# Image statistics aggregated pair by pair of strips, in a windowed attention kernel

## The diff under test

`stats` now holds one group's records. At the end of each step with k = 3, 7, 11, 15 one pair of strips (48 numbers per partition) is aggregated to mean and variance, and two one-column products write them, as a record of (count, mean, variance times count), into `pairs`. The image's aggregation reads these 16 records (48 numbers) in place of 128 (768 numbers). The group mean becomes a group sum whose divisor is folded into later operations; the write back across the groups is a `tensor_reduce` over an axis of one, and products and differences of single columns that were `tensor_tensor` become `tensor_scalar` with a column as scalar. The slot of the small chain behind the maximum is dropped; the slots behind the statistics are kept where no statistics are taken. The loop over the first image's later groups is unrolled.

```diff
-        stats = sb("stats", [P, NS, CHUNKS, 6])
+        stats = sb("stats", [P, STRIPS, CHUNKS, 6])
+        pair_moments = sb("pair_moments", [P, 2])
+
+        pairs = sb("pairs", [P, NS // 2, 3])
...
-                    yield from chain(nc.vector.tensor_tensor(dst, dst, newton[:, :], ALU.mult), base)
-
-            def group_mean(dst, src, base):
+                    yield from chain(nc.vector.tensor_scalar(dst, newton[:, :], dst, None, ALU.mult), base)
+
+            def group_sum(dst, src, base):
 
                 yield from chain(nc.vector.transpose(blocks[:, :], src[:, :]), base)
                 yield from chain(nc.vector.tensor_reduce(bsum[:, :],
                                                          blocks[:, :].rearrange("p (a b) -> p a b", b=GN_GROUP),
                                                          AX.X, ALU.add), base)
-                yield from chain(nc.vector.tensor_scalar(bmean[:, :].rearrange("p (a b) -> p a b", b=GN_GROUP),
-                                                         bsum[:, :].unsqueeze(2).to_broadcast(
-                                                             [P, BLK // GN_GROUP, GN_GROUP]),
-                                                         1.0 / GN_GROUP, None, ALU.mult), base)
-                yield from chain(nc.vector.transpose(dst[:, :], bmean[:, :]), base)
-
-            def take_stats(g, j, strip, chunks):
+                yield from chain(nc.vector.tensor_reduce(bwide[:, :].rearrange("p (a b) -> p a b", b=GN_GROUP),
+                                                         bsum[:, :].unsqueeze(2).unsqueeze(3).to_broadcast(
+                                                             [P, BLK // GN_GROUP, GN_GROUP, 1]),
+                                                         AX.X, ALU.add), base)
+                yield from chain(nc.vector.transpose(dst[:, :], bwide[:, :]), base)
+
+            def take_stats(g, j, chunks):
 
                 for c in chunks:
                     slot = j % STAT_RING
                     if c == 0:
                         dve.wait_ge(st_loaded[slot], 16 * (2 * (g - 1) + j // STAT_RING + 1))
-                    ins = nc.vector.bn_stats(stats[:, strip, c, :], st[slot][:, c * QCOL:(c + 1) * QCOL])
+                    ins = nc.vector.bn_stats(stats[:, j, c, :], st[slot][:, c * QCOL:(c + 1) * QCOL])
                     if c == CHUNKS - 1:
                         ins.then_inc(st_used[slot], 1)
 
+            def pair_has_stats(g, q):
+                for j in (2 * q, 2 * q + 1):
+                    dve.wait_ge(st_used[j % STAT_RING], 2 * (g - 1) + j // STAT_RING + 1)
+                pair_is_free(g, q)
+
+            def pair_is_free(g, q):
+
+                dve.wait_ge(pair_kept, 2 * (STRIPS // 2 * g + q) + 1)
+
+            def take_pair(g, t, q):
+
+                nc.vector.bn_aggr(pair_moments[:, :],
+                                  stats[:, 2 * q:2 * q + 2, :, :].rearrange("p s c v -> p (s c v)")).then_inc(pair_done, 1)
+                dve.wait_ge(pair_done, STRIPS // 2 * g + q + 1)
+                nc.vector.tensor_scalar(pairs[:, STRIPS // 2 * t + q, 1:2], pair_moments[:, 0:1], 1.0, None,
+                                        ALU.mult).then_inc(pair_kept, 1)
+                nc.vector.tensor_scalar(pairs[:, STRIPS // 2 * t + q, 2:3], pair_moments[:, 1:2], float(2 * COLS), None,
+                                        ALU.mult).then_inc(pair_kept, 1)
+
             def group_statistics(b, base):
 
 
-                for j in range(STAT_RING):
-                    dve.wait_ge(st_used[j], 2 * (TG * (b + 1) - 1))
+                dve.wait_ge(pair_kept, NS * (b + 1) + 1)
                 nc.vector.memset(spread[:, :], 0.0)
-
-                link(nc.vector.bn_aggr(moments[:, 0:2], stats[:, :, :, :].rearrange("p s c v -> p (s c v)")), base)
-                yield from group_mean(gmoments, moments, base)
-                yield from chain(nc.vector.tensor_tensor(newton[:, :], moments[:, 0:1], gmoments[:, 0:1],
-                                                         ALU.subtract), base)
-                yield from chain(nc.vector.tensor_tensor(spread[:, 0:1], newton[:, :], newton[:, :], ALU.mult), base)
-                yield from group_mean(gspread, spread, base)
-                yield from chain(nc.vector.scalar_tensor_tensor(gvar[:, :], gmoments[:, 1:2], GN_EPS, gspread[:, 0:1],
-                                                                ALU.add, ALU.add), base)
+                link(nc.vector.bn_aggr(moments[:, 0:2], pairs[:, :, :].rearrange("p s v -> p (s v)")), base)
+                yield from group_sum(gmoments, moments, base)
+                yield from chain(nc.vector.tensor_scalar(newton[:, :], gmoments[:, 0:1], -1.0 / GN_GROUP, moments[:, 0:1],
+                                                         ALU.mult, ALU.add), base)
+                yield from chain(nc.vector.tensor_scalar(spread[:, 0:1], newton[:, :], newton[:, :], GN_EPS,
+                                                         ALU.mult, ALU.add), base)
+                yield from group_sum(gspread, spread, base)
+                yield from chain(nc.vector.tensor_scalar(gvar[:, :], gmoments[:, 1:2], gspread[:, 0:1],
+                                                         1.0 / GN_GROUP, ALU.add, ALU.mult), base)
                 yield from reciprocal_root(root[:, :], gvar[:, :], base)
...
             def scale_shift(dst, signal, base):
-
                 yield from chain(nc.vector.tensor_copy(dst[:, 0:1], root[:, :]), base)
-                nc.vector.tensor_scalar(dst[:, 1:2], gmoments[:, 0:1], root[:, :], -1.0,
+                nc.vector.tensor_scalar(dst[:, 1:2], gmoments[:, 0:1], root[:, :], -1.0 / GN_GROUP,
                                         ALU.mult, ALU.mult).then_inc(signal, 1)
...
-            def step(g, k, last=False, stat=None, between=iter(())):
+            def step(g, k, last=False, stat=None, between=iter(()), pair=None):
                 if there(k + SCORE_LEAD, last):
                     maximum(g, k + SCORE_LEAD)
-                    next(between, None)
                 if there(k + SCORE_LEAD, last):
                     below_maximum(g, k + SCORE_LEAD)
                     next(between, None)
                 if stat is not None:
-                    take_stats(*stat[:3], stat[3])
-                    next(between, None)
+                    take_stats(*stat[:2], stat[2])
+                next(between, None)
                 if stat is not None:
-                    take_stats(*stat[:3], stat[4])
-                    next(between, None)
+                    take_stats(*stat[:2], stat[3])
+                next(between, None)
                 if there(k + SCORE_LEAD, last):
                     total(g, k + SCORE_LEAD)
                     next(between, None)
@@ -449,11 +470,15 @@
                 if there(k + SCORE_LEAD, last):
                     inverse(g, k + SCORE_LEAD)
                     next(between, None)
+                if pair is not None:
+                    pair_has_stats(pair[0], pair[2])
                 if there(k + OUTPUT_LEAD, last):
                     residual(g, k + OUTPUT_LEAD, 1)
                     next(between, None)
-
-            def body(g, strip, last=False, between=None, late=None):
+                if pair is not None:
+                    take_pair(*pair)
...
-                    step(g, k, last, None if strip is None else (g + TG + 1, j, strip + j, [c], [c + 1]), between)
+                    step(g, k, last, None if t is None else (g + TG + 1, j, [c], [c + 1]), between,
+                         (g + TG + 1, t, k // 4) if t is not None and k % 4 == 3 else None)
...
+            nc.vector.memset(pairs[:, :, 0:1], float(2 * COLS)).then_inc(pair_kept, 1)
+            for q in range(STRIPS // 2):
+                pair_is_free(0, q)
+                take_pair(0, 0, q)
+            for g in range(1, TG):
                 for j in range(STRIPS):
-                    take_stats(g, j, g * STRIPS + j, range(CHUNKS))
+                    take_stats(g, j, range(CHUNKS))
+                    if j % 2:
+                        pair_has_stats(g, j // 2)
+                        take_pair(g, g, j // 2)
...
-                take_stats(TG, j, j, range(CHUNKS))
+                take_stats(TG, j, range(CHUNKS))
+            pair_has_stats(TG, 0)
+            take_pair(TG, 0, 0)
             for k in range(-XN_LEAD, 0):
                 j = k + XN_LEAD + FILL_STRIPS
-                step(0, k, stat=(TG, j, j, [0, 1], [2, 3]) if j < STRIPS else None)
+                step(0, k, stat=(TG, j, [0, 1], [2, 3]) if j < STRIPS else None,
+                     pair=(TG, 0, j // 2) if j < STRIPS and j % 2 else None)
```

More of the change, by code:

```diff
@@ L110, in build @@
         bsum = sb("bsum", [P, BLK // GN_GROUP])
-        bmean = sb("bmean", [P, BLK])
+        bwide = sb("bwide", [P, BLK])
         gmoments = sb("gmoments", [P, BLK])
@@ L179, in build @@
         y_added = sem("y_added")
+        pair_done = sem("pair_done")
```

(28 more changed lines are left out.)

## What the kernel has to compute

```python
def _gn(v, G=32, eps=1e-5):
    g = v.reshape(B_, G, C_ // G, H_, W_)
    m = jnp.mean(g, axis=(2, 3, 4), keepdims=True)
    s = jnp.var(g, axis=(2, 3, 4), keepdims=True)
    return ((g - m) / jnp.sqrt(s + eps)).reshape(v.shape)
...
# t = _gn(x); Qw, Kw, Vw: 1x1 projections of t to 64 channels, cut into 49-token windows
attn = jax.nn.softmax(jnp.einsum('nqc,nkc->nqk', Qw, Kw) * scale, axis=-1)
ow = jnp.einsum('nqk,nkc->nqc', attn, Vw)
y = _conv1x1(ow, wo)                          # back to 128 channels, in image layout
inv = bn_gamma / jnp.sqrt(bn_var + BN_EPS)
out = x + y * inv + (bn_beta - bn_mean * inv)
```

## Baseline

| | |
|---|---|
| time, median of 3 runs | 2284.35 us (2284.01 to 2291.58) |
| profiled execution: its time; its span | 2286.84 us; 2284.9 us |
| busy: PE, DVE, ACT, POOL | 93%, 86%, 90%, 73% |
| granted TensorE clock, mean | 0.984 |
| chain that ended last | PE 84%, issue 8%, POOL 4%, DVE 3%, ACT 1% |

### Its profile

One profiled execution on the slowest core, in us unless ns is written; L12 is line 12 of the kernel. 1 busy time (PEld: TensorE's weight loads), 2 busy tenths in 40 slices (PEclk: granted clock), 3 DMA queues, 4 the chain that ended last, 5 costly groups with the idle time before them and its releaser, 6 DMA issues.

```text
span 2284.9 us, 201784 instructions
## 1 busy us (share of the span) xinstructions
PE 2128.2 (93%) x88071; PEld 1766.8 (77%) x88071; DVE 1955.4 (86%) x4343; ACT 2057.8 (90%) x3589; POOL 1662.5 (73%) x1546
## 2 busy tenths in 40 slices
PE   0289999999999999999999999999999999999998
PEld 0268887788787887788877888778877888788886
DVE  8858899888998889889898889988899888866666
ACT  0369998999899998999989999899989999999996
POOL 1257776777777777777777777677777777777774
PEclk9989999999999999999999999999999999999998
DMA  8737776777777777777777777777777777555552
GB/s 334 289 144 286 298 295 260 275 294 295 275 287 280 295 295 267 279 296 296 294 265 283 295 293 297 264 273 295 295 266 293 271 295 295 184 197 197 197 197 113
DMA packets 110785, 611.35 MB, mean 268 GB/s; under 512 B 13088, under 2 KB 13408, under 8 KB 110688
## 3 DMA queue, kind: packets, MB, share of 16 engines
q1 hardware_dynamic: 110688, 610.42, 71.4%
HBM read 404.85 MB, written 205.52 MB: 267 GB/s over the span
## 4 chain that ended last, share of the span: by engine, by line
PE 84%; issue 8%; POOL 4%; DVE 3%; ACT 1%; SPq 0%; DVEq 0%; POOLq 0%; DMA 0%; ACTq 0%
PE qk_ps L685 23%; PE tv_ps L685 16%; PE y_ps L782 16%; PE qk_ps L766 11%; PE sc_ps L748 11%; PE tv_ps L701 8%; POOL xl L279 2%; DVE moments L376 1%; POOL xh L285 1%; POOL pnorm L292 0%; DVE stats L475 0%; DVE prob L404 0%; DVE smax L397 0%; ACT xn L592 0%; ACT qk L601 0%
## 5 line engine op out<-in xcount | busy, mean ns | idle before, releaser
L279 POOL TENSOR_TENSOR xl<-xn,xh 128x784 f16<-128x784 f32 x512 | 836.3, 1633 | 0.8 <-ACT xn L592 0.4
L292 POOL TENSOR_TENSOR pnorm<-prob,rinv 128x392 f32<-128x392 f32 x512 | 433.3, 846 | 528.1 <-DVE rinv L416 528.1
L592 ACT ACTIVATE xn<-xs,gn 128x392 f32<-128x392 f32 x856 | 631.0, 738 | 64.0 <-issue 64.0
L427 DVE SCALAR_TENSOR_TENSOR os<-y_ps,bias,xs 128x392 f32<-128x392 f32 x1024 | 611.0, 597 | 8.6 <-PE y_ps L782 8.6
L365 DVE BATCH_NORM_STATS2 stats<-st 128x392 f32 (+1 forms) x992 | 505.3, 554 | 4.4 <-DMA st<-x_dram 4.4
L285 POOL CAST xh<-xn 128x784 f16<-128x784 f32 x512 | 438.9, 857 | 80.0 <-ACT xn L592 80.0
L397 DVE TENSOR_REDUCE smax<-sc_ps 128x8 f32<-128x392 f32 x512 | 289.9, 566 | 227.7 <-PE sc_ps L748 216.1
L685 PE MATMUL tv_ps<-w_hi,xh 128*64 128x64 f16 x8192 | 445.0, 196 | 27.3 <-ACT pt L612 22.3
L782 PE MATMUL y_ps<-ot,woT 64*64 64x196 f32 x8192 | 466.6, 341 | 3.5 <-issue 3.5
L685 PEld LDWEIGHTS tv_ps<-w_hi,xh 128*64 128x64 f16 x8192 | 414.1, 113 | 60.7 <-issue 30.4
L601 ACT ACTIVATE qk<-qk_ps 128x784 f32<-128x784 f32 x512 | 421.6, 824 | 31.7 <-PE qk_ps L685 16.3
(11 more groups left out here) (79 smaller groups left out, 3185.0 us busy)
## 6 DMA issues: line engine op xcount, KB each, us to landing
xs<-x_dram SPq DMA_DIRECT2D x256, 784.0 KB, 5.3
out_dram<-os SPq DMA_DIRECT2D x256, 784.0 KB, 3.7
st<-x_dram SPq DMA_DIRECT2D x248, 784.0 KB, 6.7
id_sb<-ident_dram SPq DMA_DIRECT2D x1, 64.0 KB, 4.1
wo_sb<-wo_dram SPq DMA_DIRECT2D x2, 32.0 KB, 3.6
wq_sb<-wq_dram SPq DMA_DIRECT2D x1, 32.0 KB, 5.4
wk_sb<-wk_dram SPq DMA_DIRECT2D x1, 32.0 KB, 5.1
wv_sb<-wv_dram SPq DMA_DIRECT2D x1, 32.0 KB, 4.6
```

Of the source, the lines that this page charges most:

```text
L279: nc.gpsimd.tensor_tensor(slots(xl[j], w), windows(xn[j], w), slots(xh[j], w), ALU.subtract).then_inc(xl_ready, 1)
L292: nc.gpsimd.tensor_tensor(pnorm[n % 2][:, :, 0:TOK], prob[n % 2][:, :, :], rinv[n % 2][:, :].unsqueeze(2).to_broadcast([P, PAIRS, TOK]), A ...
L427: nc.vector.scalar_tensor_tensor(po, y_ps[h][:, 0:QCOL].rearrange("p (i c) -> p i c", i=WIN), bias[:, :], px, ALU.add, ALU.add).then_inc(y ...
L592: nc.scalar.activation(xn[j % XN_RING][:, w:w + QW, :].rearrange("p w (i j) -> p w i j", j=WIN), xs[j % STRIPS][:, :].rearrange("p (i w j) ...
```

## Timing with the edit

The kernel needs nearly the same time, 0.46% more.

The kernel after took 2298.73 us (median of 6 runs, 2295.53 to 2301.62) against 2289.12 us before (6 runs beside it): ratio 1.0046, 95% interval 1.003 to 1.0062. It is slower by about 10 us, where 2273 us, faster, was forecast. The profiled executions have spans of 2297.9 and 2284.9 us.

What follows compares the result with a forecast made beforehand. The prediction took a scores-to-scores latency loop of about 4.07 us as the bound. Crossings -31 us, pairs +18 us and the start +3 us summed to -10 us: 2273 us, 8 times in 10 between 2254 and 2294.

Steps and rivals of the forecast that it cites:

- What bounds the loop: Main loop away from crossings: a latency loop from scores to next scores lasts about one 4.07 us step; VectorE idles 0.36 us.
- The gain of a crossing: At seven image crossings: shorter aggregation, subtraction no longer held up, cheaper write back; 4.5 us from each, -31 us.
- a wait of TensorE said to be 5.3 us at a crossing: Around one image crossing: TensorE's waits for ScalarE add up to 5.3 us.
- the subtraction coming first: At an image crossing: the first slot behind the maximum is gone, so the subtraction is no longer held up; no separate size.
- cheaper small operations: At an image crossing: another form of the write back across the groups should spare most of its 1.00 us.
- The price of a pair: At a step's end: 0.55 us work against 0.36 us idle, next maximum 0.2 us late; some 108 pairs, 0.17 us each, +18 us.
- The start: Ahead of the loop: 16 pairs (9 us) against 3.3 us saved in aggregation and some 4 us waiting for strips, +3 us.
- The strongest way to slower: Whole kernel: unhidden pairs +32 us, crossings only -22 us, 4 us ahead of the loop, 2298 us; chance of slower 0.15.

## Review

### Why the forecast was wrong

**What happened, and the main cause.** The kernel became about 10 us slower (ratio 1.0046, interval 1.003 to 1.0062) because the small work added for each pair of strips is longer than the gap in which it stands. VectorE has no gap from the maximum to the second residual, and 0.36 us of idle time until the next scores; in a looped group the pair takes 0.79 us from its first instruction to the next maximum. With the pairs left out of the loop the kernel took 2261.8 us, ratio 0.9891 to before: in the profiled runs they cost 40.7 us of the time from first to last maximum, for 108 pairs, and turn a gain of 31.8 us there into a loss of 8.9 us (by the medians they cost 37 us). Ahead of the first maximum 6.1 us are lost besides. In the profiled runs these make 15 us, of which the end of the run returned some 2 us (spans 2284.9 and 2297.9 us): before, the granted clock was at half for the last 12.5 us, after for the last 1.5 us.

**What bounds the loop: right as far as it was tested.** The forecast took scores, maximum, subtraction, exponential and the copies as a loop of the step's length, 4.07 us, with 0.36 us of idle time on VectorE. The runs agree: groups without pairs keep 65.3 us for 16 steps, and steps in which the maximum comes late are longer; no run changed another member of the loop. The profile after has such an overrun in numbers: four steps from 1140.49 to 1157.08 us, 16.59 us, against 16.3 us.

**The gain of a crossing: right in size, in part by luck.** Forecast were 4.5 us for each of seven, 31 us, from the long aggregation, the held-up subtraction and a wait of TensorE said to be 5.3 us at a crossing. A crossing without pairs fell from 70.05 to 65.5 us, and without any pair the loop gained 31.8 us. But the wait was 3.2 us: the other 2.1 us stand at 418.6 us, at the return to the next image, and remain. What makes up the rest is TensorE's clock, which the forecast did not have: around the end of the wait of 3.2 us its granted clock fell to half, 1.2 GHz, for 3.4 us, at each of the seven crossings before and at none after. Stretches of 16 steps with and without such a fall (67.0 or 67.3 us against 65.5 to 65.7 us, behind a return to the next image, before) price it at about 1.5 us, so 3.2 and 1.5 us give 4.7 us, an estimate, against 4.6 us measured.

The forecast also put part of the gain down to the subtraction coming first, and part to cheaper small operations. With the slots and the forms alone, the aggregation still 3.58 us long but behind the subtraction, the kernel took 2290.5 us (ratio 1.0012, interval 0.9988 to 1.0035) and the crossing 70.3 us: nothing gained. TensorE then waited 4.0 us for the normalised probabilities instead of 3.2 us for the copied ones, and its clock fell as before. VectorE has no gap here, so the long instruction delays everything behind it, and moving it past the subtraction freed nothing. The write back across the groups did fall from a mean of 605 ns (median 177) to 173 ns and the Newton product from 286 to 207 ns; other columns rose, with a pointer in place of a second tensor, from some 0.16 to 0.21 us. Together with the moved aggregation this was worth no measurable time; the forms were not run without that move.

**The price of a pair: the step that failed.** Forecast were 0.55 us of work, 0.2 us late, 0.17 us each, 18 us in all; in the profiled runs it was 0.38 us each, 41 us (37 us by the medians). Two terms of it were left out, and the sum ahead of the loop was too small:

- *The computed address.* The pair's two products write to a place that depends on the loop's counter. The queue's record shows the address computation of the first product (`FUSED_REGOPS`, 86 to 124 ns) carrying the wait for the pair's aggregation, so it can't be done ahead; the product follows with 0.17 us of idle time in front of it, and the chain is 0.79 us and not 0.53 us. With a fixed address the kernel took 2274.4 us (ratio 0.9946), 29.6 us less from first to last maximum than after, 0.35 us for each of 84 looped pairs. That chain of 0.53 us cost nothing in mid-group: four steps took 16.32 us, as many as without a pair. The forecast's 0.55 us was thus the right size for a fixed address, and all the pairs of the loop then cost 11.1 us (first to last maximum against no pairs), less than the 18 us forecast; what was mis-sized is the looped form. (Up to some 3 us of the 29.6 may be the clock's, an estimate: behind two returns to the next image a fall to half made the steps after longer, with the fixed address behind none.)
- *The branch at the end of the loop.* Every fourth pair stands in the last step, right ahead of the branch. At the end of an image (the return) the branch goes back to the start of the outer loop. Before, the queue ran ahead: that branch was taken at 956.4 us, before the second residual had begun (956.68 us). After, it stands behind the wait for the pair's aggregation: it was taken at 967.6 us, when the residual and the aggregation were done. The queue's next record came 2.7 us later before and 3.8 us later after, so VectorE idled 4.07 us instead of 2.24 us and the return took 8.3 us instead of 6.0 us. In the looped groups the last step took 4.91 us instead of 4.07 us (4.60 us where the inner loop ends). With that pair two steps earlier the return fell back to 6.0 us, the last step to 4.21 us, and the kernel to 2283.2 us (ratio 0.9987, interval 0.9967 to 1.0006). The return itself is a smaller loss than it looks: with the step behind it, it took 11.1 us before, 12.3 us after and 11.8 us with the pair moved, as a fall of the clock then followed in four of five. And with no pair in the loop at all it still took 7.0 us, so at most 1.3 of its 2.3 us can be put down to the wait.
- *The start.* The forecast counted 16 pairs ahead of the loop and +3 us (its own terms, 9 less 3.3 less 4, give under 2). There are 20, they cost up to 0.65 us each, and only 3.6 us of the waits for strips could be used against them: the image's first aggregation began at 85.55 us instead of 78.30 us, its chain then took 2.9 us less, and the first maximum came 6.1 us later.

The queue's record of the first product's address in the kernel after (count, shortest, median and longest ns, first and last start):

```profile
L388 DVEq FUSED_REGOPS  x84: 86/90/124, 170.6 to 1989.1; - x84
```

Queue and branch before (the first fence) and after (the second), by the source line of the outer loop; times are starts:

```profile
L569 DVEq COMPARE_BRANCH  x1: 56/56/56, 956.4 to 956.4; - x1
L569 DVEq MOVE  x1: 43/43/43, 959.1 to 959.1; - x1
```

```profile
L605 DVEq COMPARE_BRANCH  x1: 62/62/62, 967.6 to 967.6; - x1
L605 DVEq MOVE  x1: 43/43/43, 971.4 to 971.4; - x1
```

And the timeline of VectorE in the kernel after at that return:

```profile
967.13 0.36 DVE L385 BATCH_NORM_AGGREGATE pair_moments<-stats 128x2 f32<-128x48 f32 x1
967.53 0.15 DVE L388 TENSOR_SCALAR pairs<-pair_moments 128x1 f32<-128x1 f32 x1
967.60 0.14 DVE L390 TENSOR_SCALAR pairs<-pair_moments 128x1 f32<-128x1 f32 x1
971.81 0.57 DVE L419 TENSOR_REDUCE smax<-sc_ps 128x8 f32<-128x392 f32 x1 [4.07 <-issue]
```

VectorE waits for no other engine here ("issue"); its queue has no record from 967.6 to 971.4 us. The Trainium skill, page "Runtime: NRT & Kernel Launch", section "Instruction fetch mechanics", says that a taken branch to a target outside the resident window has to fetch the target by DMA before the engine goes on. No run shows what was resident, but the trace agrees with that as far as it goes: 2.7 and 3.8 us on the branch that leads far back, and under 0.4 us on the short one that closes the inner loop (221.7 us, next record at 222.1 us). The same page calls this one reason why control flow at run time is dear; here about 0.5 us of it was hidden behind the residual before (2.7 us, and 2.24 us of idle time), and none of it after.

**The strongest way to slower: right in time, half right in reason.** It named 2298 us, from 0.3 us per pair with nothing hidden and 3.2 us back per crossing. The time came out within 1 us of it, but the parts are other ones: 0.38 us per pair, 4.6 us per crossing, 6 us at the start and 2 us back at the end. That the sums agree is luck.

**What stays open.** From the branch to the queue's next record it was 1.1 us longer after than before. Without any pair in the loop it was still 3.5 to 3.6 us (return 7.0 us), and with the fourth pair moved 2.8 to 2.9 us (return 6.0 us). In the short ones the branch was taken 0.33 us ahead of the last residual, in the one without pairs only with it; why was not isolated. Nor is it shown what decides whether the clock falls behind a return: it did in two of the five before and in four of five with the fourth pair moved, with a like wait of TensorE of 2.0 to 2.4 us. Each of the changed small operations was not run by itself.

### What to carry to other kernels

Work that is "off the critical path" in a full engine has to be priced against the idle time at the very place where it goes, from the start of its first instruction to the start of the next one that others wait for, its own waits and address computations in that; in mid-group 0.53 us cost nothing here and 0.79 us cost 0.3 us each time (16.59 against 16.3 us for four steps). Don't put a wait on the engine's own result at the end of a loop's body: here it kept the queue from reaching the branch ahead of time; and take an address that depends on the counter away from an instruction that has to wait. The long instruction on an engine without gaps was cured here by making it shorter, not by moving it past its neighbour. And when TensorE is starved, look at its granted clock around the wait: the wait of 3.2 us cost some 4.6 us.

### What the runs showed of the hardware

- An instruction with an address computed in registers hands its wait to the computation: from the start of an aggregation with two products behind it to the next instruction's start it was 0.79 us with computed, 0.53 us with fixed addresses.
- VectorE's aggregation of 48 elements takes 0.36 us, of 768 elements 3.58 us.
- Before, at each of seven crossings, TensorE's granted clock was at half (1.2 GHz) for 3.4 us (once 6.8 us) around the end of a wait of 3.2 us; where that wait was gone it stayed at full. With the shorter waits of some 2.1 us at a return to the next image it fell in some images and not in others. Groups of 16 steps with one such fall took about 1.5 us longer than those without.
- After the branch back to the start of the outer loop the queue's next record came 2.7 us (before), 3.8 us (after), 3.5 to 3.6 us (no pairs in the loop) and 2.8 to 2.9 us (fourth pair moved) later, after the inner loop's branch under 0.4 us.
- The write back of 8 sums to 32 columns took 163 to 1503 ns (median 177, mean 605) as a multiplication with a constant and 173 ns on average as a reduction over an axis of one. The one of 1.00 us before ran from 353.74 to 354.74 us, and GpSimd's subtraction of 1.63 us from 353.07 to 354.70 us: the two ended together. No run took GpSimd away to test it.
